# Two chunks of logits move between two pairs of adjacency pieces in TensorE's order

**Profiler page.** The page is one execution under the profiler, slowest core; times in us unless marked ns, Lnnn a source line. Parts: engine busy times, 40 slices in busy tenths (PEclk is TensorE's granted clock), DMA queues, the critical chain, the costliest instruction groups (busy, mean ns, idle before and its releaser), DMA issues.

```text
span 2602.2 us, 37206 instructions
## 1 busy us (share of the span) xinstructions
PE 2294.8 (88%) x10052; PEld 1919.7 (74%) x10052; DVE 2167.1 (83%) x5244; ACT 1813.8 (70%) x1265; POOL 1283.1 (49%) x3080
## 2 busy tenths in 40 slices
PE   6879999999999999999976999979599799999835
PEld 3458888888888888887765887867487688777734
DVE  6498889888888988898516999899899899998973
ACT  3687778877788878786038777767478677777630
POOL 0134445444454454454004566746466566666552
PEclk9989999999999999999987999989799899999977
DMA  4247777877778777777783777767477677777645
GB/s 157 73 128 185 199 202 190 220 190 193 189 202 221 202 198 199 203 198 209 189 271 103 197 198 194 198 166 198 106 200 193 173 190 199 195 194 188 170 100 118
DMA packets 710703, 474.82 MB, mean 182 GB/s; under 512 B 556256, under 2 KB 627488, under 8 KB 693984
## 3 DMA queue, kind: packets, MB, share of 16 engines
q1 hardware_dynamic: 710368, 471.43, 67.8%
HBM read 305.63 MB, written 165.68 MB: 181 GB/s over the span
## 4 chain that ended last, share of the span: by engine, by line
issue 46%; POOLq 37%; POOL 14%; DVE 2%; DMA 1%; DVEq 1%; SPq 0%; PE 0%
POOLq L492 37%; POOL thr L529 5%; POOL frac L510 3%; POOL walk L503 1%; POOL frac L505 1%; POOL x_t L555 1%; POOL y_t L558 1%; POOL thr L533 1%; POOL walk L520 1%; POOL floor L501 1%; DMA t_s<-M 0%; DVEq L837 0%; POOL frac L502 0%; DVE cand L935 0%; DVE M L926 0%
## 5 line engine op out<-in xcount | busy, mean ns | idle before, releaser
L664 PE MATMUL psA<-XA,AT 128*128 128x256 f32 x4096 | 930.0, 386 | 121.8 <-DMA AT<-t_s 121.6
L664 PEld LDWEIGHTS psA<-XA,AT 128*128 128x128 f32 x4096 | 809.0, 199 | 229.0 <-DMA AT<-t_s 144.3
L645 PE MATMUL psR<-XB,adj 128*128 128x257 f32 (+1 forms) x4096 | 915.8, 381 | 3.3 <-DMA adj<-adj_dram 3.3
L645 PEld LDWEIGHTS psR<-XB,adj 128*128 128x128 f32 x4096 | 780.9, 191 | 120.9 <-DMA adj<-adj_dram 4.0
L764 ACT ACTIVATE sink<-E,thr 128x4096 uint8<-128x4096 f32 x192 | 712.7, 3712 | 201.2 <-DVE thr L911 99.2
L771 ACT ACTIVATE sink<-E,thr 128x4096 uint8<-128x4096 f32 x192 | 712.7, 3712 | 15.1 <-issue 0.4
L1144 DVE TENSOR_SCALAR_CACHE_REDUCE E<-psL 128x1024 f32<-128x1024 f32 x256 | 306.6, 1218 | 93.1 <-PE psL L622 83.0
L935 DVE MAX8 cand<-M 128x8 f32<-128x256 f32 x1040 | 352.3, 413 | 4.8
L516 POOL TENSOR_TENSOR walk<-power 128x2 f32<-128x2 f32 x192 | 127.7, 665 | 444.9 <-ACT power L779 444.9
L621 PE MATMUL psL<-K,qt 128*128 128x512 f32 x512 | 231.9, 453 | 129.7 <-DVE E L1144 107.1
L926 DVE SCALAR_TENSOR_TENSOR M<-E,thr 128x2048 f32<-128x2048 f32 x130 | 306.0, 2354 | 46.3 <-POOL thr L533 36.7
(11 more groups left out here) (175 smaller groups left out, 2096.5 us busy)
## 6 DMA issues: line engine op xcount, KB each, us to landing
adj<-adj_dram SPq DMA_DIRECT2D x512, 256.0 KB, 5.8
t_s<-M SPq DMA_DIRECT2D x512, 256.0 KB, 4.4
AT<-t_s SPq DMA_DIRECT2D x512, 256.0 KB, 5.0
qt<-q_s SPq DMA_DIRECT2D x64, 128.0 KB, 6.3
XB<-x_dram SPq DMA_DIRECT2D x4, 1024.0 KB, 10.0
zf<-x_s SPq DMA_DIRECT2D x32, 128.0 KB, 6.6
y_s<-y_t SPq DMA_DIRECT2D x32, 128.0 KB, 6.4
z_s<-z_t SPq DMA_DIRECT2D x32, 128.0 KB, 3.2
```

The costliest lines, as they stand in the source:

```text
L645: last = nc.tensor.matmul(psR[:, 0:w], adj[:, j % RING, k * P:(k + 1) * P], XB[:, jt, 0:w], start=False, stop=(jt == NT - 1))
L664: last = nc.tensor.matmul(psA[:, 0:D], lhs[:, h, j // 2, j % 2], XA[:, jt, 0:D], start=(jt == 0), stop=(jt == NT - 1))
```

**Starting point.**

| what | value |
|---|---|
| median of 3 runs | 2598.58 us (2598.49 to 2602.14) |
| the profiled execution | 2604.01 us, span 2602.2 us |
| TensorE busy | 2294.8 us (88%) |
| VectorE busy | 2167.1 us (83%) |
| ScalarE busy | 1813.8 us (70%) |
| TensorE busy, 600 to 800 us and 1000 to 1200 us | 196.08 and 195.78 us |
| VectorE busy, the same two stretches | 174.05 and 180.03 us |
| granted TensorE clock, the same two stretches | 0.99 and 1.00 |

**Task.**

```python
def _top_p_attention(X, W1, W2, W3):
    q = X @ W1.T @ W2.T
    k = X @ W3.T
    probs = jax.nn.softmax(q @ k.T / TAU, axis=-1)
    idx = jnp.argsort(-probs, axis=-1)
    sp = jnp.take_along_axis(probs, idx, axis=-1)
    cs = jnp.cumsum(sp, axis=-1)
    keep_sorted = cs - sp < TOP_P
    rows = jnp.arange(probs.shape[0])[:, None]
    mask = jnp.zeros(probs.shape, dtype=bool).at[rows, idx].set(keep_sorted)
    A = probs * mask
    return A / jnp.maximum(A.sum(-1, keepdims=True), 1e-12)

h = jnp.maximum(_layernorm(x), 0.0)
R = adj + jnp.eye(N)
R = R / R.sum(-1, keepdims=True)
Xf = Xa = h
for n in range(2):
    A = _top_p_attention(Xa, W1, W2, W3)
    Xf = R @ Xf
    Xa = A @ Xa
    Z = Z + Xf @ U1[n].T + Xa @ U2[n].T
out = x + layernorm(h + Z) * ln_g + ln_b
```

**Modification.** In TensorE's body, chunks 2 and 3 of a tile are no longer computed at the start of the body after that of chunks 0 and 1. They are computed in the same body, behind the second half of the attention product, between two of the adjacency pieces and the other two. The transposes of `turn_posts` stay at the end of the body, now with these chunks ahead of them. In the second step `a[3]` is 0 and there are no such transposes, so that TensorE's order there stays the same.

```diff
             def body(n, b):
                 j = first_piece[n, b]
                 a = places(n, b)
-                if tile(b + 2):
-                    logits(n, b + 2, 2)
-                    logits(n, b + 2, 3)
-                adjacency(j, a[0])
-                adjacency(j + a[0], a[1])
+                adjacency(j, a[0] + a[1])
                 if n == 0 and has_event(b - 1):
                     project(b - 1)
                 for i in x1_tiles(n, b):
@@
                     logits(n, b + 3, 1)
                 if tile(b - 1):
                     attention(n, b - 1, 1)
-                adjacency(j + a[0] + a[1], a[2] + a[3])
+                adjacency(j + a[0] + a[1], a[2])
+                if tile(b + 3):
+                    logits(n, b + 3, 2)
+                    logits(n, b + 3, 3)
+                adjacency(j + a[0] + a[1] + a[2], a[3])
                 if n == 0 and has_event(b):
                     turn_posts(b)
```

**Predicted.** The prediction took a loop from search to search, 37.75 us against 35.8 us a body, to bound the first step: 28 x 1.95 = 55 us, reduced to 50 us, giving 2648 us, 8 times in 10 between 2630 and 2663 us.

**Effect.** Slower: a run takes 3.6% more time than it did.

The changed kernel takes 2694.81 us (median of 4 runs, 2689.82 to 2701.22) against 2600.36 us; the ratio is 1.0365 (95% interval 1.0343 to 1.0388). It is slower by 94 us. The forecast had the direction, but 2694.81 us lies outside its range of 2630 to 2663 us.

What follows compares the result with a forecast made beforehand.

Steps and rivals of the forecast that it cites:

- the direction: Whole kernel: slower by over 0.2%, chance 0.91; within 0.2% 0.04, faster by over 0.2% 0.05.
- a loop that closes once in every body of the first step: First step, search to next search: 24.12, 4.80, 1.0, 3.56 and 4.27 us, sum 37.75 us against 35.8 us a body.
- where the loss is: First step: 28 bodies with moved chunks and transposes, 28 x 1.95 = 55 us; the second step keeps its order.
- the earlier third chunk: First step: VectorE's wait for it, 37.5 us in 24 bodies; having it earlier is of no use, the threshold ends last.
- the size: Whole kernel: 50 us slower, 2648 us, 8 times in 10 between 2630 and 2663 us.
- two terms of the sum: First step, TensorE's links in the loop: fourth chunk about 1.0 us, two adjacency pieces 3.56 us.
- the allowance: First step: a little off the 55 us for first and last bodies and less crowded DMA, leaving 50 us.
- The way to the other side: First step: ScalarE and threshold absorb later transposes, TensorE lets about 25 us through, 2574 us; faster by over 0.2%: 0.05.

**Why the prediction was right in its mechanism and wrong in its size.**

**Right: the direction and the cause.** The main cause of the 94 us is a loop that closes once in every body of the first step. VectorE's search leads to its next turn and its next reads of logits; these free the two PSUM buffers; only then can TensorE compute the fourth chunk, two adjacency pieces and the transposes; ScalarE's copy of these stands ahead of its last power, on which the threshold and so the next search wait. The forecast added this up to 37.75 us against 35.8 us, and in the changed kernel the bodies in which TensorE kept its full clock take 37.75, 37.75 and 38.13 us from search to search (1113.80, 1151.55, 1189.30, 1227.43 us). That two of them fit to the hundredth is luck, as small errors cancel: the pieces were put at 3.56 us and take 3.48 there, and 0.06 us between VectorE's read and the chunk was left out. The loop is shown from both ends. With the transposes moved ahead of the chunks the kernel takes 2601.82 us (ratio 0.9993), and with TensorE's new order kept and only ScalarE's copy put behind the exponential it takes 2604.38 us (ratio 1.0049), where the change as it is has 1.0365. The second cut leaves 0.5%, 14 us, that was not explained. In both, VectorE's wait for the threshold, 114 us from 300 to 1200 us in the changed kernel, is gone.

**Right: where the loss is.** The forecast counted 28 bodies and expected nothing from the second step. Bodies went from 35.84 to 39.12 us, 28 x 3.28 = 92 us, and the last copy that belongs to the first step starts 92.2 us later.

**Right: the earlier third chunk is of no use.** VectorE had waited 37.5 us for it and no longer does, but the threshold came last. Even with the transposes ahead of the chunks the kernel gains nothing (ratio 0.9975 to 1.0012): TensorE, busy for 195 to 197 of every 200 us before, had little idle time to give.

**Wrong: the size, in two terms of the sum.** The forecast said that TensorE would wait for buffers in most bodies, but it priced the work behind that wait as it runs with no wait ahead of it: 1.0 us for the fourth chunk and 3.56 us for two pieces. What the wait does to the clock was put at nothing. In the changed kernel TensorE is idle for 2.0 to 3.0 us before the chunks, and behind 20 of 24 such waits the granted clock falls to 0.50, 1.2 GHz of 2.4, where the same work had 1.00 before. In one body the fourth chunk takes 1.68 us and the pieces 4.46, 1.58 us more inside the loop. The Trainium skill, "TensorE: Matmul & The Clock Gate", Part 1, lists two states of the clock, 1.2 and 2.4 GHz, with the lower one as that of an idle engine; the trace agrees. Over the first step a body takes 39.12 us, 1.24 us more than the 37.88 us of the bodies at full clock, and 28 x 1.24 = 35 us. With 2.48 us of useless matmuls put into that wait, in a run on another chip, the clock stays at 1.00, the chunk takes 1.03 us and the pieces 3.47, a body takes 37.89 us, and the ratio is 1.0260 in place of 1.0365. So of the 3.28 us a body, about 2.05 are the loop at full clock and 1.23 the clock; by the ratios the clock's part is smaller, 27 us or 1.0 us a body.

The trace of the kernel before had the sign of it. TensorE waited there for a turned half now and then, and behind one such wait the attention half took 8.66 us where others take 7.08 (timeline, then the stage view with the granted clock of 0.50):

```profile
588.29 8.66 PE L664 MATMUL psA<-XA,AT 128*128 128x256 f32 x32 [2.43 <-DMA AT<-t_s]
```

```profile
588.20:591.20 3.00, 2.91 (x7) 2.38 (x8) 2.78 (x5) 3.00 (x1) 2.58 (x3) 0.50 1.08 386
```

The mean granted clock of that stretch, 0.99 from 400 to 600 us, hides it.

**Wrong: the allowance.** About 5 us was taken off for first and last bodies and for less crowded DMA. The measured 92 us of the first step are the full 28 bodies, and nothing came off.

**The way to the other side did not open.** The forecast's strongest argument for a gain was that ScalarE and the threshold might absorb the later transposes. ScalarE had waited for them before too, from 300 to 1200 us 65.9 us in 25 bodies, and 147.4 us in 23 after; an engine that already waits for something has nothing to absorb with.

**What to carry to other kernels.**

Before moving work ahead of a small instruction in an engine's order, follow what hangs on that instruction through the other engines' orders, and ask if the moved work waits for something that the same chain releases: if so, a loop is closed and its length is the new period. Add the loop up from rows, and where it makes TensorE idle ahead of a link, look in the trace at hand for waits of that length and for the granted clock in the few microseconds behind them; if it falls to 0.50 there, price the links behind at the low clock. A loop can be cut at more than one edge: here one copy moved in ScalarE's order gave back all but 14 us of the loss, where undoing the order of TensorE gave back all of it.

**What the runs showed of the hardware.**

- Idle times of 2.0 to 3.0 us, once every 39 us, in a TensorE that is otherwise busy, were followed by a granted clock of 0.50 in 20 of 24 cases, at once or up to 2 us into the matmuls behind. In the other four (2.22, 2.03, 2.56 and 2.95 us) the clock stayed at 1.00, so the length of the wait alone does not decide it. In the runs where the waits for buffers were 1.0 us and shorter, the clock stood at 1.00 from 400 to 1000 us.
- TensorE with 28 x 2.48 = 69 us more work finished the first step 30 us earlier (1376.1 against 1406.5 us, on two chips whose kernels before differ by 10 us in all), since that work kept its clock up.
- An fp32 matmul of 255 columns shows as two records of 0.206 us each: 11 of them took 4.54 us.
